# Graph network kernel: four one-hot buffers, with ScalarE making part of them, in the counting stage

### Which function is being tuned?

```python
def _gin_conv(x, src, dst, W1, b1, W2, b2):
    agg = jax.ops.segment_sum(x[src], dst, num_segments=N_NODES)
    h = x + agg
    h = jnp.maximum(h @ W1 + b1, 0.0)
    return h @ W2 + b2

x = _layernorm(x + gin(x, edge_index), axis=-1)            # two _gin_conv
x = _layernorm(x + attention(x, edge_index), axis=-1)      # two layers, softmax over incoming edges
x = _layernorm(x + gated_blocks(x, src, dst), axis=-1)     # four segment sums with a gated update
x = _layernorm(x + edge_filter(x, edge_attr_64, src, dst), axis=-1)
```

### Which lines change?

There are four buffers of one-hot rows in place of two: step n uses the pair n & 1, so that the buffer's number comes from a register, on VectorE and on TensorE. VectorE makes the narrow rows of the first chunk of a step and the wide rows of both. ScalarE makes the narrow rows of the second chunk, by two operations, relu(1 - |lane - value|), each of which it waits for before it goes on, and it reads the bounds of each strip too. It evicts the counts of strip w - 1 after it has made its rows of strip w. The first group of four strips stands ahead of the loop.

```diff
-        pick_lo = m.sb("b_pick_lo", [P, 2, P], BF16)
-        pick_key = m.sb("b_pick_key", [P, 2, KEYS], BF16)
+        pick_lo = m.sb("b_pick_lo", [P, 4, P], BF16)
+        pick_key = m.sb("b_pick_key", [P, 4, KEYS], BF16)
+        away = m.sb("b_away", [P, P])
...
+        def rowof(pick, o):
+            return pick[:, ds(o, 1), :].rearrange("p o c -> p (o c)")
...
-                dve.drain().then_inc(used, 2)
+                dve.drain().then_inc(used, 4)
...
                                 c = dve.snap((n - w + NWIN) * 2 + b)
+                                o = dve.snap((n & 1) * 2 + b)
                                 dve.wait_ge(used, n * 2 + b + 1)
-                                dve.tensor_scalar(pick_lo[:, b, :], lane[:, 0:P], lof[:, ds(c, 1)], None, ALU.is_equal)
-                                dve.tensor_scalar(pick_key[:, b, :], lane[:, :], base[:, ds(w, 1)], keyf[:, ds(c, 1)],
+                                if b == 0:
+                                    dve.tensor_scalar(rowof(pick_lo, o), lane[:, 0:P], lof[:, ds(c, 1)], None, ALU.is_equal)
+                                dve.tensor_scalar(rowof(pick_key, o), lane[:, :], base[:, ds(w, 1)], keyf[:, ds(c, 1)],
                                                   ALU.add, ALU.is_equal).then_inc(picked, 1)
...
-                with act.Fori(0, NT) as t:
-                    for q in range(PER):
-                        act.wait_ge(closed, t * PER + q + 1)
-                        for h, lo, hi in halves:
-                            act.activation(...ACT.Copy).then_inc(moved, 1)
+                def place(t, q):
+                    w = act.snap(t * PER + q)
+                    lo, hi = bounds(act, w)
+                    with act.Fori(lo, hi) as n:
+                        c = act.snap((n - w + NWIN) * 2 + 1)
+                        o = act.snap((n & 1) * 2 + 1)
+                        act.activation(away[:, :], lanef[:, 0:P], ACT.Abs, bias=lof[:, ds(c, 1)], scale=-1.0).then_inc(away_made, 1)
+                        act.wait_ge(used, n * 2 + 2)
+                        act.wait_ge(away_made, n + 1)
+                        act.activation(rowof(pick_lo, o), away[:, :], ACT.Relu, bias=1.0, scale=-1.0).then_inc(placed, 1)
+                        act.wait_ge(placed, n + 1)
+
+                def move(t, q):
+                    act.wait_ge(closed, t * PER + q + 1)
+                    for h, lo, hi in halves:
+                        act.activation(...ACT.Copy).then_inc(moved, 1)
+
+                def rest(t):
+                    for q in range(1, PER):
+                        place(t, q)
+                        move(t, q - 1)
+                place(0, 0)
+                rest(0)
+                with act.Fori(1, NT) as t:
+                    place(t, 0)
+                    move(t - 1, PER - 1)
+                    rest(t)
+                move(NT - 1, PER - 1)
...
+                                o = pe.snap((n & 1) * 2 + b)
                                 pe.wait_ge(picked, n * 2 + b + 1)
+                                if b == 1:
+                                    pe.wait_ge(placed, n + 1)
                                 for h, a, z in halves:
-                                    mm = pe.matmul(acc[q % 2][:, h, 0:z - a], pick_lo[:, b, :], pick_key[:, b, a:z],
+                                    mm = pe.matmul(acc[q % 2][:, h, 0:z - a], rowof(pick_lo, o), pick_key[:, ds(o, 1), a:z].rearrange("p o c -> p (o c)"),
                                                    start=False, stop=False, skip_group_check=True)
```

More of the change, by code:

```diff
@@ L180, in build_counts @@
         acc = [m.ps(f"b_acc{s}", [P, 2, BANK]) for s in range(2)]
-        loaded, ready, picked, used, closed, moved, diag = (
-            m.sem(f"b_{n}") for n in ("loaded", "ready", "picked", "used", "closed", "moved", "diag"))
+        loaded, ready, picked, placed, away_made, used, closed, moved, diag = (
+            m.sem(f"b_{n}") for n in ("loaded", "ready", "picked", "placed", "away_made", "used", "closed", "moved", "diag"))
         halves = ((0, 0, KEYS_L), (1, KEYS_L, KEYS))
@@ L261, in _ @@
                 act.sem_inc(moved, 2)
-                with act.Fori(0, NT) as t:
-                    for q in range(PER):
-                        act.wait_ge(closed, t * PER + q + 1)
-                        for h, lo, hi in halves:
-                            act.activation(AT[:, lo // WIN:hi // WIN, ds(t * P + q * WIN, WIN)],
-                                           acc[q % 2][:, h, 0:hi - lo].rearrange("p (j d) -> p j d", d=WIN),
-                                           ACT.Copy).then_inc(moved, 1)
+                act.wait_ge(ready, 3)
+                def place(t, q):
[12 more added lines that the diff above has]
+                    for h, lo, hi in halves:
+                        act.activation(AT[:, lo // WIN:hi // WIN, ds(t * P + q * WIN, WIN)],
+                                       acc[q % 2][:, h, 0:hi - lo].rearrange("p (j d) -> p j d", d=WIN),
+                                       ACT.Copy).then_inc(moved, 1)
+                def rest(t):
[9 more added lines that the diff above has]
+                move(NT - 1, PER - 1)
             @block.tensor
```

### Where does the old version spend its time?

How to read it: one execution, slowest core, us unless ns; L and a number is a source line. 1 busy time by engine, 2 the same in 40 slices (tenths; PEclk the granted TensorE clock), 3 DMA queues, 4 the chain that set the end, 5 groups by cost and what they waited for, 6 DMA issues and landing times. The chain is left out here.

```text
span 7317.4 us, 102509 instructions
## 1 busy us (share of the span) xinstructions
PE 4523.1 (62%) x26702; PEld 3106.8 (42%) x26703; DVE 3802.9 (52%) x8560; ACT 1188.2 (16%) x1987; POOL 3551.5 (49%) x3658
## 2 busy tenths in 40 slices
PE   1666666941777677762555555555777776666674
PEld 0111133631555555541444444443544454444443
DVE  8777741544877777783444444454111244444443
ACT  0111110121111111111111111111111211111111
POOL 0222235024566666633555565632666555555552
PEclk9999997975888888885666677677888877777776
DMA  4000042012333333332222222234222222222223
GB/s 169 13 15 13 13 155 62 22 39 83 92 101 105 106 102 108 98 81 69 61 60 66 60 67 59 67 53 170 59 60 64 57 60 58 59 60 61 59 59 43
DMA packets 332968, 513.66 MB, mean 70 GB/s; under 512 B 104565, under 2 KB 245919, under 8 KB 322966
## 3 DMA queue, kind: packets, MB, share of 16 engines
q0 software_dynamic: 130656, 290.33, 16.2%
q1 hardware_dynamic: 202166, 221.78, 9.3%
HBM read 409.97 MB, written 101.86 MB: 70 GB/s over the span
## 5 line engine op out<-in xcount | busy, mean ns | idle before, releaser
L1027 POOL DMA_INDIRECT e_ring<-att_rows,e_near x1792 | 1806.5, 1008 | 1129.6 <-issue 507.7
L1785 POOL DMA_INDIRECT e_nodes<-x,e_edges x832 | 817.5, 983 | 576.3 <-DVEq L1884 310.2
L1094 PE MATMUL e_psum<-e_ring,e_whole_pick 128*128 128x264 f32 (+1 forms) x3584 | 943.9, 420 | 236.2 <-DVE e_ring L1254 167.6
L1172 DVE TENSOR_TENSOR e_prod<-e_px,e_ring 128x512 f32<-128x512 f32 x672 | 460.5, 685 | 986.9 <-remote 709.1
L1049 PE MATMUL e_px<-t_parts,e_pick 128*128 x5376 | 733.2, 278 | 377.3 <-issue 238.0
L1094 PEld LDWEIGHTS e_psum<-e_ring,e_whole_pick 128*128 128x128 f32 x3584 | 718.7, 247 | 363.8 <-issue 200.7
L1049 PEld LDWEIGHTS e_px<-t_parts,e_pick 128*128 128x128 bf16 x5376 | 471.9, 111 | 510.0 <-issue 381.3
L285 PE MATMUL b_acc<-b_pick_key,b_pick_lo 128*128 128x416 bf16 (+1 forms) x1960 | 497.3, 341 | 169.2 <-DVE b_pick_key L256 137.3
L1136 ACT ACTIVATE e_whole_pick<-e_pturn 128x512 f32<-128x512 bf16 x448 | 266.6, 595 | 1972.1 <-remote 1100.1
L355 PE MATMUL r_pa<-gru_counts,gru_parts 128*128 x3000 | 449.6, 315 | 136.5 <-DMA r_bh<-in_gru_bh 117.5
L1701 POOL DMA_INDIRECT sorted<-rx_held,rx_index x432 | 424.6, 983 | 221.8 <-issue 211.7
(11 more groups left out here) (336 smaller groups left out, 6258.3 us busy)
## 6 DMA issues: line engine op xcount, KB each, us to landing
e_relb<-place SPq DMA_DIRECT2D x56, 1024.0 KB
e_ring<-att_rows,e_near POOLq DMA_INDIRECT x1792
sorted<-o_fill SPq DMA_DIRECT2D x11, 2508.0 KB
e_edges<-sorted SPq DMA_DIRECT2D x209, 132.0 KB
kept<-gin_counts SPq DMA_DIRECT2D x5, 4000.0 KB
gru_counts<-kept SPq DMA_DIRECT2D x5, 4000.0 KB
rx_held<-in_edge_rows POOLq DMA_DIRECT2D x52, 297.0 KB
e_nodes<-x,e_edges POOLq DMA_INDIRECT x832
```

The costliest lines, as they stand in the source:

```text
L1027: pool.indirect_dma_start(out=ring[:, s, r, 0:wd + HEADS], out_offset=None, in_=xrows, in_offset=bass.IndirectOffsetOnAxis(ap=near[:, s, r ...
L1094: mm = pe.matmul(psum[q % 2][:, 0:RING], whole_pick[:, q % 2, c, :], ring[:, s, q * G + c, :], start=(c == 0), stop=(c == G - 1))
L1172: dve.tensor_tensor(prod[:, g % 4, :].rearrange("p (x c) -> p x c", x=XB), px[g % 2][:, :].rearrange("p (x c) -> p x c", x=XB), ring[:, 1 ...
L1785: pool.indirect_dma_start(out=nodes[:, s, u, :], out_offset=None, in_=source, in_offset=bass.IndirectOffsetOnAxis(ap=edges[:, q, u, RBF + ...
```

### How fast was the old version?

| what | before |
|---|---|
| median of three runs | 7327.77 us (7327.51 to 7342.26) |
| the profiled execution | 7318.97 us, its span 7317.4 us |
| counting stage, first to last one-hot row | 157.6 to 994.4 us |
| in 200 to 500 us (300 us): VectorE busy | 216.95 us |
| TensorE busy, granted clock | 202.47 us, 0.99 |
| ScalarE busy | 43.27 us |
| GpSimd busy | 69.01 us |

### Did it help?

Slower: a run takes 1.7% more time than it did.

| what | before | after |
|---|---|---|
| median on one chip | 7336.95 us (7327.27 to 7344.92, 8 runs) | 7461.87 us (7437.08 to 7472.76, 8 runs) |
| ratio, 95% interval | 1 | 1.0167 [1.0151, 1.0183] |
| the profiled execution, its span | 7318.97 us, 7317.4 us | 7451.07 us, 7449.5 us |
| counting stage, TensorE's first step to its last closing matmul | 158 to 995 us | 159 to 1116 us |

The change made the kernel slower, by about 125 us. The stage grew from 837 to 957 us, 120 of the 132 us that lie between the two profiled spans.

A forecast was written before the change was run, and what follows sets the result against it. ScalarE was to bound the counting stage: 4.9 x 1.1 = 5.4 us, eviction 0.9 and bounds 1.3 to 1.7 make 7.6 to 8.0 us a strip against 8.37, about 60 us less: 7265 us, range 7165 to 7375.

The forecast's parts named there:

- ScalarE, not VectorE, sets the pace: Counting stage: ScalarE's chain bounds a strip at 7.6 to 8.0 us, so the stage gives back 40 to 80 us.
- register work that nothing hides: ScalarE's step in the counting stage: 0.3 to 0.5 us for registers and the loop, an estimate.
- VectorE's pace: 0.97 us a step: Counting stage: 0.17 + 2 x 0.40 us a step once wait and one narrow operation go; 6.6 us a strip, 175 us less.
- the wait for TensorE that four buffers were to remove: VectorE in the counting stage: 185 us in all waiting for a buffer back, read as about 0.2 us a step.
- ScalarE's step: 1.1 us: Counting stage: two operations about 0.65 us, two completions of some 0.05 us, register work 0.3 to 0.5 us.
- the low end of the gain that was predicted: Counting stage: predicted to give back 40 to 80 us, about 60; the low end is 40 us.
- The way to slower that the prediction named: ScalarE's register work and completions make its step 1.4 us: 9.4 us a strip, 100 us more; slower by over 0.2%: 0.22.

The follow-up runs named there:

- run 162: Not a label: 162 counts register instructions of about 0.7 us in the changed kernel with TensorE's operands fixed, which took 7479.24 us, ratio 1.0037.

### Why was the prediction wrong?

The prediction said 7265 us, about 60 us faster (range 7165 to 7375). Measured were 7461.87 us against 7336.95 us, a ratio of 1.0167.

**The main cause.** The number of the buffer comes from a register, so TensorE's own stream got 7 register instructions more a step to work out addresses, and one for the second wait. Each takes about 0.09 us of the sequencer. With 11 register instructions, a branch and four matmuls in it, a step came every 1.54 us; it came every 1.42 us before. Over 490 steps and 100 strips this is 90 to 100 of the 120 us by which the stage grew. The other 20 to 30 us are single register instructions that took about 0.7 us, which the last section comes to.

It is shown from both sides. With TensorE reading fixed addresses and all else of the change kept, the step fell to 1.31 us and the stage from 957 to 882 us, and the kernel was 0.37% slower than before in place of 1.67%. With six such instructions a step put on TensorE alone in the old kernel, its step rose from 1.42 to 1.67 us and it was 2.21% slower, 164 us, some 50 us of them by a lower granted clock.

**The step that failed: "ScalarE, not VectorE, sets the pace".** The sum took in a pace for VectorE and one for ScalarE and had none for TensorE. It counted "register work that nothing hides" for ScalarE alone, and not for TensorE, whose operands the diff moved to registers four times a step, nor for VectorE. TensorE is busy with matmuls for only two thirds of the time (202.47 of 300 us before, 197.74 after), which made it look as if it had room. But the instructions that fill a sequencer do not count as busy. The row that shows it is one that the profile's page leaves out: the view by source line had TensorE's loop of before, with one compare and branch of 208 ns and a few register instructions, none of them for operands, and from their starts a price for each could have been read.

**VectorE's pace: 0.97 us a step was too small as well.** The sum took the starts of VectorE's three operations and had nothing for the address and loop instructions between the last operation of a step and the first of the next. In the kernel after, the three start within 0.57 us of each other, but ten register and branch instructions run beside and behind them. With fixed operands on TensorE, VectorE's step was 1.31 us, and its wait for a free buffer held nothing up. So moving a narrow row to ScalarE and taking away the wait could bring the step from 1.42 to about 1.31 us and not to 0.97. In the changed kernel itself, at 1.54 us, the wait for TensorE that four buffers were to remove rose from 185 to 350 us, since a deeper ring does not help when the engine that empties it is the slow one. (The prediction read that wait as about 0.2 us a step; 185 us over 490 steps are 0.38 us. The forecast did not use it.)

**ScalarE's step: 1.1 us was too small.** It measured 1.33 us where nothing held it: 0.40 us for the operation with a bias column, 0.21 us to the next, 0.31 us for that, and 0.40 us over the loop's end. The operations were estimated at about 0.65 us and are 0.71; the two gaps at 0.4 to 0.6 and are 0.61. The Trainium skill, "ScalarE: Activation LUTs", section "What ACT_TABLE_LOAD costs", puts an ACTIVATE with a pointer bias at about 280 + 0.833 N ns, which is an estimate of 387 ns at 128 columns, and one with immediates at 186 + 0.833 N, 293 ns. The trace agrees within 6%: 401 and 309 ns.

**What the moved work was worth.** With fixed operands on TensorE, VectorE's and ScalarE's steps of 1.31 to 1.32 us set the pace, and the kernel still took 7479 us against 7451 us before on the same chip, 0.37% more. But register instructions of about 0.7 us on these two engines stand in that run 162 times. Without the distances that hold them the stage would have been about 800 us, an estimate, some 40 us less than the 837 us of before, the low end of the gain that was predicted. With ScalarE's part alone and two buffers at fixed addresses the kernel took 7429 us against 7451 us, 0.34% less, with the step at 1.42 us as before; its stage of 860 us is not shorter than the one in the trace of before, and what made the kernel faster is open. A kernel with four buffers and fixed addresses on all engines was not tried.

**The way to slower that the prediction named** was a ScalarE step of 1.4 us, 7430 us. The direction came true by another engine: in the changed kernel ScalarE waited 196 us for TensorE.

**What a register costs in a branch and beside it.** The Trainium skill, "Advanced Engine Details and Errata", section "Control Flow Timing", has a compare-and-branch at about 108 ns. This case's TensorE records 208 ns for it in the median, and the next instruction starts 0.27 us after it; on VectorE the record's median is 56 ns. The measurement decides: on TensorE, a taken loop end costs as much as three register instructions.

### What carries over to other kernels?

A buffer that is chosen by a register is paid for in the stream of every engine that touches it, about 0.09 us for each register instruction on TensorE here, and VectorE's step had a floor of 1.31 us by the same kind of instructions. So count the register and branch instructions of a loop on each engine before trusting "busy" shares; if the sum with the loads and matmuls comes near the step's time, deeper buffering by register makes it worse. Taking the number once a step and keeping both operands in one tile, two instructions less, brought the time from 1.67% to 0.66% above that of the kernel before; unrolling so that all addresses are fixed was not tried.

### What did the runs show that was not expected?

- Single register instructions, of 0.03 to 0.3 us as a rule, took about 0.7 us in bursts once every four strips. The maxima in the rows of the kernel after show it (704 to 712 ns on TensorE, where the loop's line of before has 32 to 232). Counted from the records of the stage on VectorE, ScalarE and TensorE, for those of 0.6 to 0.8 us, with the stage as it was (TensorE's first to last step) and as an estimate of what it would be if every distance of steps were as long as the mean of those without one in it or in the 1.5 us ahead:

| kernel | number | stage, us | without them, us |
|---|---|---|---|
| before | 0 | 836 | 836 |
| after | 84 | 956 | 926 |
| after, again on another chip | 143 | 995 | 926 |
| after, TensorE with fixed operands | 162 | 881 | 798 |
| ScalarE's part alone, two fixed buffers | 18 | 859 | 850 |
| four buffers alone | 128 | 930 | 873 |
| after, two register instructions fewer on TensorE | 211 | 896 | 831 |
| registers on TensorE alone | 2 | 1010 | 1009 |

  The two runs of the kernel after differ by 39 us and agree without them, which puts the second run's longer stage down to them. All of them lie within 0.3 us of one of GpSimd's indirect sends, which go out in 24 bursts of seven. The kernel before has none though it makes the same sends. They are many in the kernels whose VectorE takes its buffer's number from a register (84 to 211), and few in the other three (0, 18 and 2), but no run moved VectorE's registers alone. It is not the loading of instructions by DMA: in the kernel after no packet of those queues moved between 208 and 1121 us. Why these instructions are slow beside the sends in some kernels and not in others is open; a kernel without the sends was not tried.

The view of the source line of the loop in the kernel after, run again:

```profile
L313 PEldq FUSED_REGOPS  x490: 3/50/722, 157.1 to 1153.0; - x164
...
L313 PEldq COMPARE_BRANCH  x490: 3/208/715, 159.4 to 1154.2; - x164
```

and the same line where only TensorE has registers:

```profile
L284 PEldq FUSED_REGOPS  x490: 50/50/50, 157.2 to 1168.4; - x164
...
L284 PEldq COMPARE_BRANCH  x490: 13/208/247, 159.1 to 1169.5; - x164
```

- TensorE's granted clock in the stage, between 200 and 500 us, was 0.99 before, 0.91 after, 0.89 with fixed operands on TensorE and 0.81 with registers on TensorE alone: a mean of stretches at full speed (2.4 GHz) and at half (1.2 GHz). It does not go by the step alone, as the kernel with fixed operands has the shortest step, 1.31 us, and 0.89. A matmul of the steps takes 336 to 339 ns at full speed and about 525 ns at half in the median. Whether that costs time depends on what sets the pace: in the kernel after the median step is 1.541 us at either level, since the sequencer is the slower; with registers on TensorE alone it is 1.66 us at full and 1.99 us at half speed. The views of that stretch, of the kernel after and of that with registers on TensorE alone (us, then busy us and instructions of each engine, granted clock, DMA share, GB/s):

```profile
200.00:500.00 300.00, 197.74 (x741) 67.67 (x742) 166.83 (x465) 137.77 (x372) 66.21 (x80) 0.91 0.04 13
```

```profile
200.00:500.00 300.00, 201.01 (x693) 67.06 (x694) 179.28 (x579) 35.37 (x64) 65.05 (x78) 0.81 0.05 13
```

- The same kernel before took 7337, 7451 and 7439 us on three chips. Against 7451 us the 7462 us of the changed kernel would have looked like a loss of under 0.2%, in place of 1.7%.
